# A sequence layer with routed experts: 17 units instead of 18 with copied weight blocks, a reordered front, routing in quarters, whole-row scatters and one block of the program

**Trace summary.** One profiled execution on the slowest core, in us unless ns is written; L12 is line 12 of the kernel. 1 busy time (PEld: TensorE's weight loads), 2 busy tenths in 40 slices (PEclk: granted clock), 3 DMA queues, 4 the chain that ended last, 5 costly groups with the idle time before them and its releaser, 6 DMA issues.

```text
span 4336.8 us, 54757 instructions; the slowest of 8 cores (4296.8 to 4336.8 us)
## 1 busy us (share of the span) xinstructions
PE 4058.3 (94%) x21168; PEld 1973.3 (46%) x21168; DVE 1338.0 (31%) x2613; ACT 712.3 (16%) x1177; POOL 528.3 (12%) x591
## 2 busy tenths in 40 slices
PE   5999999857939999999999999999999999999997
PEld 2444444423424444444444444555555454545453
DVE  5455555655631221221221211222121213131312
ACT  3354444532310000000000000000000000000000
POOL 1000000000031111111111114111111111111113
PEclk9999999979969999999999999999999999999998
DMA  9113122236779998889888889987777777777775
GB/s 148 31 31 59 31 49 51 52 90 203 169 166 200 177 172 165 166 160 165 165 161 158 151 164 222 215 134 124 119 122 124 123 118 123 124 122 119 124 124 139
DMA packets 96827, 570.31 MB, mean 132 GB/s; under 512 B 13040, under 2 KB 21488, under 8 KB 39168
## 3 DMA queue, kind: packets, MB, share of 16 engines
q0 software_dynamic: 75888, 493.10, 64.6%
q1 hardware_dynamic: 20688, 73.71, 6.1%
HBM read 954.92 MB, written 60.87 MB: 234 GB/s over the span
## 4 chain that ended last, share of the span: by engine, by line
PE 69%; issue 1%; another core or an unknown queue 0%; DMA 0%; POOL 0%; DVE 0%; ACT 0%; POOLq 0%; DVEq 0%; ACTq 0%
PE pg L1157 23%; PE pu L1163 23%; PE py L1181 23%; PE pg L1131 0%; DMA yac<-xln_d,idxt 0%; POOL tabu L941 0%; DVE yac L1113 0%; ACT xs L1058 0%; DVE xs L1093 0%; POOL out_s L987 0%; POOL wsl L966 0%; POOLq L1039 0%; ACTq L1057 0%; DVEq L1109 0%
## 5 line engine op out<-in xcount | busy, mean ns | idle before, releaser
L1157 PE MATMUL pg<-xs,wsl 128*128 128x512 bf16 (+1 forms) x5120 | 1051.1, 358 | 6.3 <-issue 5.2
L1163 PE MATMUL pu<-xs,wsl 128*128 128x512 bf16 (+1 forms) x5120 | 1048.5, 358 | 0.0
L1181 PE MATMUL py<-wsl,hb 128*128 128x512 bf16 x4608 | 1002.8, 380 | 15.9 <-DVE yac L1113 15.9
L1103 DVE TENSOR_TENSOR hb<-tmp,pu 128x512 bf16<-128x512 bf16 x320 | 203.0, 634 | 1783.0 <-PE pu L1163 1756.0
L1157 PEld LDWEIGHTS pg<-xs,wsl 128*128 128x128 bf16 x5120 | 501.2, 98 | 505.1 <-issue 10.3
L1163 PEld LDWEIGHTS pu<-xs,wsl 128*128 128x128 bf16 x5120 | 501.2, 98 | 495.5 <-issue 1.1
L1181 PEld LDWEIGHTS py<-wsl,hb 128*128 128x128 bf16 x4608 | 450.8, 98 | 559.1 <-issue 22.6
L966 POOL DMA_INDIRECT wsl<-wall,idxw x384 | 360.0, 938 | 2537.8 <-PE pu L1163 1708.5
L1113 DVE SCALAR_TENSOR_TENSOR yac<-py,tabu,yac 128x512 f32<-128x512 f32 x576 | 431.3, 751 | 587.3 <-PE py L1181 566.8
L1066 ACT ACTIVATE tmp<-pg 128x512 bf16<-128x512 f32 x320 | 177.4, 554 | 2526.6 <-PE pg L1157 2427.7
L817 PE MATMUL pw<-wod,osl 128*128 128x512 bf16 x1024 | 230.2, 387 | 46.6 <-DMA osl<-o_s 19.9
(11 more groups left out here) (118 smaller groups left out, 1689.5 us busy)
## 6 DMA issues: line engine op xcount, KB each, us to landing
xt<-x_tm SPq DMA_DIRECT2D x16, 1024.0 KB
x_d<-xt SPq DMA_DIRECT2D x16, 1024.0 KB, 13.0
xb<-x_fm POOLq DMA_DIRECT2D x16, 512.0 KB, 46.7
wod<-wi POOLq DMA_DIRECT2D x4, 2048.0 KB, 15.5
wqb<-wq POOLq DMA_DIRECT2D x16, 512.0 KB, 5.6
wfb<-wf POOLq DMA_DIRECT2D x16, 512.0 KB, 8.5
o_s<-osb SPq DMA_DIRECT2D x64, 128.0 KB, 1.8
wod<-wo POOLq DMA_DIRECT2D x4, 2048.0 KB, 23.0
```

The source lines that it names most:

```text
L1103: v.tensor_tensor(hb[:, c0:c0 + w * 128], tmp4[n % 2][:, 0:w * 128], pu[n % 2][:, 0:w * 128], ALU.mult).then_inc(s_hm, 1)
L1157: mm = t.matmul(pg[n % 2][:, 0:w * 128], wt[:, k * 128:(k + 1) * 128], xs_of(k, off, w), start=(k == 0), stop=(k == NK - 1))
L1163: mm = t.matmul(pu[n % 2][:, 0:w * 128], wt[:, H + k * 128:H + (k + 1) * 128], xs_of(k, off, w), start=(k == 0), stop=(k == NK - 1))
L1181: mm = t.matmul(py[y % 4][:], hb[:, h0:h0 + 128], wt[:, c * 512:(c + 1) * 512], start=(c == 0), stop=(c == FC - 1))
```

**Old kernel.**

- median of 3 runs: 4412.42 us
- profiled execution: 4338.45 us, span 4336.8 us
- TensorE busy: 4058.3 us (94%), 21168 matmuls
- weight loads on TensorE: 1973.3 us (46%), 98 ns each
- VectorE / ScalarE / GpSimd busy: 1338.0 / 712.3 / 528.3 us
- mean granted TensorE clock: 0.974 of full
- cores: 4296.8 to 4336.8 us
- DMA share, 1300 to 2700 us / 2700 to 4200 us: 0.92 / 0.78

**Computes.**

```python
def _L0_attn_ref(x, Wq, Wf, Wi, Wo, g_weight):          # H = 2048, 16 heads of 128
    q, f, i = x @ Wq, x @ Wf, x @ Wi
    q = q * sigmoid(q) * DK ** -0.5
    g = log_sigmoid(f)
    k = 1.0 - exp(g)
    # per head: h = h * exp(g_t) + k_t v_t^T ;  o_t = q_t h   (scan over time)
    return _rms_norm(o, g_weight) @ Wo
def _L0_ffn_ref(x, gate_w, w_gate, w_up, w_down):       # E = 2 experts, FF = 8192
    probs = softmax(x @ gate_w.T)
    sel, top_w = argmax(probs), max(probs)
    y = (silu(x @ w_gate[e].T) * (x @ w_up[e].T)) @ w_down[e].T
    return y of the selected expert * top_w
x = x + _L0_attn_ref(_layernorm(x), ...)
x = x + _L0_ffn_ref(_layernorm(x), ...)
```

**Patch.**

- Units: tiles (4, 4, 6, 2, 1) in groups (0, 1) and (2, 3, 4), 17 units. In the second group the six slots hold pairs: the block of tile 2's expert and the block of the other expert. ScalarE copies the one that tile 3 needs into wp2 (two units), VectorE the one that tile 4 needs into wp1 (one unit), each chosen by a register, each buffer single.
- Front: S(0) waits for quarters of its input; V, Q and F tiles of head 0 alternate; the last heads' pieces are spread over paired Q and F tiles; the output weights are loaded into wod and the freed input buffer during and right after the front, the first two slices of head outputs are read back before the meeting point, and the last head's two slices of them stay on chip. The first weight quarter is scaled by the norm's weight before it.
- Routing: residual, statistics and gate product go in quarters of 512 columns; the wait for the stored residual moves into the experts stage.
- Experts: four units' rows are gathered first; scatters of whole rows in the first group, half rows in the second, instead of quarters.
- The three blocks become one; the engines meet twice on a semaphore.

```diff
-TILES = (4, 4, 8, 2)
-GROUPS = ((0, 1), (2, 3))
+TILES = (4, 4, 6, 2, 1)
+GROUPS = ((0, 1), (2, 3, 4))
...
+        order = [("S", 0), ("S", 1)]
         for s in range(NSL):
...
+            order += [("V", 0, tb) for tb in range(4 * s, 4 * s + 4)] + [("Q", 0, s), ("F", 0, s)]
+            if s + 2 < NSL:
+                order.append(("S", s + 2))
...
+            else:
+                for s in (0, 2):
+                    quanta += [("Q", h, s), ("Q", h, s + 1), ("F", h, s), ("F", h, s + 1)]
+            slot0.append(len(quanta))
+
+        late = [slot0[12] + i for i in (0, 2, 4, 8, 10)]
+        late += [slot0[h] + i for h in (13, 14, 15) for i in (0, 1, 4, 5)]
+        late += [len(quanta) + i for i in range(6)]
...
+                g.wait_ge(s_pp, len(tiles))
+                for db in (2, 3):
+                    g.dma_start(out=wod[db], in_=wo[db]).then_inc(s_wo[db], 16)
...
+                            sy.dma_start(out=osl01[s][:, 0:(NH - 1) * 512],
+                                         in_=o_s[s][:, 0:(NH - 1) * 512]).then_inc(s_osl[s], 16)
...
-                    v.drain()
-                    for db in range(4):
-                        v.bn_stats(st6[i % 2][:, db * 6:(db + 1) * 6], x1[:, db * 512:(db + 1) * 512])
+                        v.drain()
+                        v.bn_stats(st6[i % 2][:, db * 6:(db + 1) * 6], x1[:, d])
+                        v.scalar_tensor_tensor(junk[:, d], x1[:, d], 1.0, gdt[:, d], ALU.mult, ALU.mult,
+                                               accum_out=sg4[i % 2][:, db:db + 1])
...
+                    if tl == 2 and last:
+                        stream += [(2, ch * FC + f), (3, ch * FC + f)]
+                        freed += [(s_mu, n), (s_mu, n)]
...
+                    if n >= n_lead + NSLOT:
+                        p = (n - NSLOT - n_lead) // 2
+                        g.wait_ge(s_pk2, 2 * p + 2)
+                        g.wait_ge(s_pk1, 2 * p + 2)
...
+                def scatter_half(hf, j):
+                    u = gunits[1][j]
+                    g.wait_ge(s_ye, evicted(1, 2 * hf + 1, j))
+                    g.indirect_dma_start(
+                        out=out_s.rearrange("(t c) d -> t (c d)", c=2),
+                        out_offset=bass.IndirectOffsetOnAxis(ap=idx2[:, u:u + 1], axis=0),
+                        in_=yac[j][:, hf * 1024:(hf + 1) * 1024], in_offset=None,
+                        element_offset=hf * 1024).then_inc(s_sc[j], 16)
...
+                def pick2(p):
+
+                    if p >= n_pair:
+                        return
+                    for b in (n_lead + 2 * p, n_lead + 2 * p + 1):
+                        s_.wait_ge(s_ws[b % NSLOT], 16 * (b // NSLOT + 1))
+                    for hf in range(2):
+                        if p >= 1:
+                            s_.wait_ge(*used[p - 1][0][hf])
+                        c0 = (2 * p % NSLOT) * 2 * H + hf * H
+                        s_.copy(wp2[:, hf * H:(hf + 1) * H],
+                                wslt[:, c0:c0 + 3 * H][:, bass.ds(v2, H)]).then_inc(s_pk2, 1)
...
+                            wt = wsl[slot % NSLOT] if tl < 3 else wp2 if tl == 3 else wp1
+                            if tl >= 3:
+                                p = (slot - n_lead) // 2
+                                t.wait_ge(s_pk2 if tl == 3 else s_pk1, 2 * p + 2)
...
+        with nc.Block() as blk:
+            @blk.gpsimd
+            def _(g):
+                front_pool(g)
+                meet(g, 1)
+                route_pool(g)
+                meet(g, 2)
+                experts_pool(g)
```

More of the change, by code:

```diff
@@ L102, in build_program, with meet @@
         s_bar = sem("s_bar")
[L103 to L117, removed]
+        def meet(e, n):
+            e.drain()
+            e.sem_inc(s_bar, 1)
+            e.wait_ge(s_bar, 5 * n)
         s_cst = sem("s_cst")
@@ L122, in build_program @@
         s_pcg = sem("s_pcg")
-        s_x = [sem(f"s_x{i}") for i in range(NSL)]
+        s_x0 = [sem(f"s_x0{i}") for i in range(4)]
+        s_x = [sem(f"s_x{i}") for i in range(1, NSL)]
         s_sq = sem("s_sq")
@@ L147, in build_program @@
         s_wo = [sem(f"s_wo{i}") for i in range(4)]
+        s_osl = [sem(f"s_osl{i}") for i in range(NSL)]
+        s_gw = sem("s_gw")
         wo_scope = ExitStack()
         wod01 = [wo_scope.enter_context(nc.sbuf_tensor(f"wod{i}", [128, NK * 512], BF16)) for i in range(2)]
-        order = []
+        order = [("S", 0), ("S", 1)]
         for s in range(NSL):
[L156 to L161, removed]
@@ L176, in build_program @@
[L176 to L188, removed]
@@ L189, in build_program @@
-        for sl in range(n_slot, n_slot + 8):
+            order += [("V", 0, tb) for tb in range(4 * s, 4 * s + 4)] + [("Q", 0, s), ("F", 0, s)]
+            if s + 2 < NSL:
+                order.append(("S", s + 2))
+        quanta = []
+        slot0 = [0, 0]
+        for h in range(1, NH):
+            if h <= 12:
+                quanta += [("Q", h, s) for s in range(NSL)] + [("F", h, s) for s in range(NSL)]
+                quanta += [("V", (h - 1) // 4 + 1, 4 * ((h - 1) % 4) + s) for s in range(NSL)]
+            else:
+                for s in (0, 2):
+                    quanta += [("Q", h, s), ("Q", h, s + 1), ("F", h, s), ("F", h, s + 1)]
+            slot0.append(len(quanta))
@@ new lines, in build_program @@
+        late = [slot0[12] + i for i in (0, 2, 4, 8, 10)]
+        late += [slot0[h] + i for h in (13, 14, 15) for i in (0, 1, 4, 5)]
+        late += [len(quanta) + i for i in range(6)]
+        at_slot = {}
+        for g in range(4 * NH):
+            if g < 44:
+                b0 = slot0[g // 4 + 1] + 3 * (g % 4)
+                at = (b0, b0 + 2, b0 + 4)
+            else:
+                at = late[g - 44:g - 41]
+            at_slot.setdefault(at[0], []).append((2, "A", g))
+            at_slot.setdefault(at[1], []).append((1, "B", g))
+            at_slot.setdefault(at[2], []).append((0, "C", g))
@@ L190, in build_program @@
+        for sl in range(max(at_slot) + 1):
+            order += quanta[sl:sl + 1]
             for (_, piece, g) in sorted(at_slot.get(sl, []), key=lambda z: (z[0], z[2])):
@@ L198, in build_program @@
         tile_no = {x: i for i, x in enumerate(tiles)}
+        xb = wo_scope.enter_context(nc.sbuf_tensor("xb", [128, NK * T], BF16))
+        wod = wod01 + [xb[:, 8192 * i:8192 * (i + 1)] for i in range(2)]
+        osl01 = [xb[:, 8192 * i:8192 * (i + 1)] for i in (2, 3)]
         with ExitStack() as ph:
             Ep = ph.enter_context
-            xb = Ep(nc.sbuf_tensor("xb", [128, NK * T], BF16))
             wqb = [Ep(nc.sbuf_tensor(f"wqb{i}", [128, NK * 128], BF16)) for i in range(2)]
@@ L286, in _ @@
                         "(p c) d -> p (c d)", c=4), in_=czero).then_inc(s_c2, 16)
+                stored = [0, 0, 0]
                 for g in range(4 * NH):
+                    if g == 4 * (NH - 1):
+                        sy.wait_ge(s_pp, len(tiles))
+                        for s in range(2):
+                            last = 4 * (NH - 2) + s
+                            sy.wait_ge(s_ost[last % 3], 16 * (last // 3 + 1))
+                            for j in range(3):
+                                done = len([k for k in range(s, last, 4) if k % 3 == j])
+                                if done:
+                                    sy.wait_ge(s_ost[j], 16 * len(range(j, last + 1, 3)))
+                            sy.dma_start(out=osl01[s][:, 0:(NH - 1) * 512],
+                                         in_=o_s[s][:, 0:(NH - 1) * 512]).then_inc(s_osl[s], 16)
+                    if g in at_home:
+                        continue
                     sy.wait_ge(s_oe, g + 1)
@@ L290, in _, with front_tensor @@
                                  in_=osb[g % 3][:]).then_inc(s_ost[g % 3], 16)
+                    stored[g % 3] += 1
                 for j in range(3):
-                    sy.wait_ge(s_ost[j], 16 * len(range(j, 4 * NH, 3)))
-            @blk.tensor
-            def _(t):
+                    sy.wait_ge(s_ost[j], 16 * stored[j])
+            def front_tensor(t):
                 t.wait_ge(s_cst, 48)
@@ L471, in _, with front_vector @@
                         if g >= 3:
-                            s_.wait_ge(s_ost[g % 3], 16 * (g // 3))
+                            s_.wait_ge(s_ost[g % 3], 16 * len([k for k in range(g % 3, g, 3) if k not in at_home]))
                         s_.wait_ge(s_pC, g + 1)
-                        s_.copy(osb[g % 3][:], op[:]).then_inc(s_oe, 1)
-            @blk.vector
-            def _(v):
+                        to = osl01[g % 4][:, (NH - 1) * 512:NH * 512] if g in at_home else osb[g % 3][:]
+                        s_.copy(to, op[:]).then_inc(s_oe, 1)
+            def front_vector(v):
                 held = []
@@ L564, in _ @@
                         hh.then_inc(s_hb, 1)
-        barrier()
-        s_osl = [sem(f"s_osl{i}") for i in range(NSL)]
-        s_gw = sem("s_gw")
```

(124 more changed lines are left out.)

204 lines of the change are left out of this document (98 added, 106 removed).

**Estimate beforehand.** TensorE was taken to bound the kernel, busy 4058 of a 4337 us span. From about 4345 us, 120 us for the removed unit and 67 us of idle time, about 187 us, come off: 4160 us, range 4085 to 4235.

**Outcome.** The kernel now needs 4.6% less time.

The changed kernel is faster: the ratio of its times to those of before is 0.9544, 95% interval [0.9502, 0.9586]. Its profiled execution took 4158.38 us (span 4156.8 us); the one of before took 4338.45 us. The medians of all runs, 4299.01 and 4388.58 us, also hold executions in which one die's cores had a lower granted clock; the ratio leaves those out. By the ratio the gain is about 199 us (4160/0.9544 less 4160); the two profiled executions lie 180 us apart, as the one of before was shorter than the others measured beside the changed kernel (4353.2 us and more).

A forecast was written before the change was run, and what follows sets the result against it.

The forecast's parts named there:

- the unit's: Second expert group: removing one unit saves 141 us of TensorE work with the down matmuls, 120 us taken as likeliest.
- the idle time's: TensorE's idle time around the three stages: 67 us were to be won back.
- the one from 141 to 120 us: Second expert group: some 66 us go if 128-column matmuls can't start faster than their 98 ns weight load; 120 us likeliest.
- The copies: Experts stage: ScalarE and VectorE are idle mostly; every copy has most of a pair's 16 us before TensorE wants it.
- the forecast's way to the slower side: Single-buffer copies hold TensorE 4 us in each of 96 pairs, 400 us, ending at 4560 us; slower by over 2%: 0.03.
- the front's start: Start of the front: the change gives 12 us.
- its border with routing: Stretch from 870 to 980 us, TensorE idle for 56 us: denser last heads, early loads and one block return 40 us.
- TensorE's wait of 19.9 us for the head outputs: Border of front and routing: this wait mostly goes.
- The experts' start: First rows gather (34.7 us) starts a little sooner, without the wait for the stored residual: 15 us.
- The scatters: Experts stage: the changed scatters give nothing.

**Why the prediction was right or wrong.**

The direction and the time were right: 4160 us were forecast, in a range of 4085 to 4235 us, and the profiled execution took 4158.38 us. That it came out within 2 us is luck in part: two terms of the sum missed in opposite directions, the unit's by over 20 us one way and the idle time's by over 30 us the other.

**Main cause.** The gain is the eighteenth unit, taken out without a longer weight stream. With the experts stage of before put back under the changed front and routing, the kernel took 4310.52 us instead of 4158.38 us, and the stretch from the first gate matmul to the end 3026.7 us instead of 2886.8 us on the median core (before: 3034.0 us). With 17 units but every tile gathering its own weights it took 4463.64 us, at a ratio to before of 1.0264 [1.0187, 1.0342], with the DMA engines' share at 1.02. So the smaller TensorE work is what shortens the time, and the copies are what keep it from becoming a DMA-bound stage.

**The unit's size was too small.** The prediction took 141 us from busy time divided by the count and kept 120 us as likeliest, as 128-column matmuls might start no faster than their weight load of 98 ns lasts. Measured, from the first gate matmul to the end, the new experts stage won 140 us against the old one under the same front and 147 us against before. The step that failed is the one from 141 to 120 us: the load of 98 ns set no bound. The rate of 141 us was off too. The timeline of the changed kernel, start and length of each run of 16 in us:

```profile
2642.84 2.76 PE L1258 MATMUL pg<-xs,wslt 128*128 128x384 bf16 x16
2645.44 2.76 PE L1264 MATMUL pu<-xs,wslt 128*128 128x384 bf16 x16
2648.04 1.91 PE L1258 MATMUL pg<-xs,wp 128*128 128x256 bf16 x16
2649.79 1.91 PE L1264 MATMUL pu<-xs,wp 128*128 128x256 bf16 x16
2651.54 1.06 PE L1258 MATMUL pg<-xs,wp 128*128 128x128 bf16 x16
2652.43 1.02 PE L1264 MATMUL pu<-xs,wp 128*128 128x128 bf16 x14
```

From start to start, 16 matmuls of 384 columns take 2.60 us (0.1625 each), of 256 columns 1.75 us (0.109), of 128 columns 0.89 us (0.0556). Runs of 512 columns start 3.45 us apart (0.216). Busy time counts the end of each run, which overlaps the next: 2.76 us for what costs 2.60 us. With the starts the sum is 2048 x (2 x 0.216 - 2 x 0.1625 - 0.0556) = 105 us, and 256 x 0.216 = 55 us for the down matmuls, 160 us in all, of which TensorE's waits took some back. With quarter-row scatters kept, the second group shrank from 1687.5 to 1545.6 us, by 142 us; so the 141 us of busy time over count are near the measured gain by two errors that cancel: 19 us too little work taken out, and 18 us of new waits left out. The loads of 98 ns overlap each other and the matmuls, as 16 of them lie within 0.99 us in this row, which has start and length in us:

```profile
2691.82 0.99 PEld L1258 LDWEIGHTS pg<-xs,wp 128*128 128x128 bf16 x16
```

The Trainium skill's "TensorE: Matmul & The Clock Gate", section "Wait — 56ns, not 53.3ns?", has 55.6 and 215.7 ns from start to start at 128 and 512 columns at 2.4 GHz; this trace agrees with 55.6 and 216 ns, with a weight load for every matmul.

**The copies were nearly free, as forecast.** ScalarE took 1.90 us for each of 192 half copies, VectorE 0.69 us, in steps of some 16 us. TensorE's matmuls on copied blocks waited 0.8 us (down), 3.9 us (up, for nothing the profile names) and 0.0 us (gate), and from 2800 to 4000 us TensorE was busy for at least 1197.95 of 1200 us on every core. So the forecast's way to the slower side, copies that hold TensorE for 4 us in each of 96 pairs, did not happen. What the prediction left out is an indirect price at the start of the second group, where weight blocks land late: a copy that waits for its block holds the silu behind it on ScalarE, and TensorE waits for that silu, 0.7 to 7.8 us in sum on six of the eight cores, and not at all in the kernel before. The Trainium skill's "ScalarE: Activation LUTs", section "What ACT_TABLE_LOAD costs", gives 186 ns + 0.833 ns per element for an ACTIVATE without pointer operands, by which an estimate for 2048 elements is 1.89 us; the copies of this trace agree with it, at 1896 ns.

**The idle time was sized too large.** 67 us were forecast from the front, routing and the start of the experts; 34 us came, on the median core. Of the 52 us for the front's start and its border with routing, 11.8 us had arrived at the first output matmul and 22.8 us at the end of routing.
- The front's start came as forecast in its first part: the first matmul at 17.5 instead of 33.7 us, the first V tile at 53.2 instead of 60.2 us on the slowest cores. But the last Q or F tile ends at about the same time, 895.4 against 896.0 us. The pieces of the last heads moved from behind the tiles to between them, and the tail after the tiles shrank from 35 to 26 us: the denser schedule moved work, and TensorE's waits for VectorE's state update did not fall (67.2 us after, 63.9 us before).
- TensorE's wait of 19.9 us for the head outputs was expected to go for the most part; it only changed its place. The loads that were issued early keep the DMA engines busy, and a wait of 18.6 us at the meeting took its place. With the early loads undone the first output matmul came no later (936.6 against 938.1 us). With the last stores no longer waited for at the meeting it came 6.6 us sooner, and TensorE then waited 11.7 us for the load itself. The windows of the changed kernel's slowest core show why: the two that follow the loads' issue at 896 to 902 us have a DMA share of 1.01 and 0.90 (before: 0.07 and 0.21), and the two stores of head outputs in them took 19.52 and 16.91 us from issue to landing, against 2.0 us for the median one.

```profile
880.00:900.00 20.00, 13.62 (x92) 7.36 (x91) 12.37 (x33) 13.19 (x23) 1.19 (x2) 0.89 0.11 27
900.00:920.00 20.00, 6.19 (x59) 5.14 (x59) 14.90 (x47) 4.70 (x11) 0.00 (x0) 0.50 1.01 160
920.00:940.00 20.00, 1.01 (x8) 0.86 (x10) 3.01 (x12) 1.45 (x3) 0.00 (x0) 0.50 0.90 254
```

```profile
900.29 19.52 DMA o_s<-osb
...
922.44 16.91 DMA o_s<-osb
```

- What the early loads do bring lies in routing, 10.7 us at the first gate matmul: TensorE waited 6.1 us there for the first evictions (and 2.8 us for a square). Before it had waited 15.0 us for them, and 11.6 us for the scaling of the output weights:

```profile
PE pw L817 <- DVE xt L739: 15.0, 1, 15.0
PE pw L817 <- DVE wod L723: 11.6, 1, 11.6
```

- The experts' start was forecast at 15 us, and 11.4 us came, by the medians of the last rank and the first gate matmul (63.1 us before, 51.7 us after). With the old start put back the stretch took 63.4 us. With the old start but the later wait for the stored residual, in the kernel whose tiles gather their own weights, it took 56.7 us. The single cores of before spread from 45 to 78 us, so the size is loose.

**The scatters were worth nothing, as forecast,** but not because nothing happened. With quarter rows put back the time stayed (4157.97 us): the larger scatters take 11 us of waits out of the second group (1545.6 to 1534.5 us) and come with a wait of 12.3 us at the border of the groups, where the reload of the turned rows lands late. That wait is what the first group lost against before: it takes 1352.3 us with the larger scatters, 1340.7 us with quarter rows and 1344.4 us before.

**What stays open.** Why that reload lands later with whole-row scatters was not separated; the share of the DMA engines in the stretch before the border is 1.02 in the changed kernel and 1.01 before, so it doesn't tell them apart. Why TensorE of the changed kernel waits 10.9 us before 384-column matmuls with no reason that the profile names, on the slowest core, is not known. The ratio's gain of about 199 us holds some 18 us more than the two traces show. The parts of the front's new order were not run one by one.

**What to carry to other kernels.**

To price a change in matmul shapes, take the distance between the starts of neighbouring runs from the timeline, not busy time over count; here the latter hid 19 us of the 160 us of TensorE work that was taken out. Then take off the waits that come anew, some 18 us here. A unit of work taken away pays if the stream that feeds it doesn't grow: copy on an idle engine what is already on chip before reading it a second time, and look at what stands behind the copy on that engine, as it waits when the copy waits. And a load issued early only helps if the DMA engines have time for it before the next meeting; look at the DMA share of the stretch it moves into, and at which small stores have to land behind it.

**What the runs showed of the hardware.**

- 128-column matmuls with a weight load of 98 ns before each start every 55.6 ns (0.89 us for 16), 256-column ones every 109 ns, 384-column ones every 162.5 ns.
- Stores of 128 KB of head outputs land in 2.0 us in the median; the two issued at 900 and 922 us, with the early loads in flight, took 19.5 and 16.9 us. The first held ScalarE for 6.8 us and, through it, TensorE for 4.9 us; the second held the meeting.
- Three streams of weight blocks through 16 DMA engines took 19.3 us for three blocks, 6.4 us each; in the window from 2800 to 4000 us the engines moved 172 GB/s at a share of 1.02.
